# Paired silus, statistics and low parts moved between stages, and rank sums sent to TensorE in fp32, in a two-layer fp32 kernel

### What is the reference?

```python
s = silu(x @ w_gate.T)                       # 2048 x 2752
s = set_to_zero(s, the I/2 smallest |s| of each row)
x = layernorm(x + (s * (x @ w_up.T)) @ w_down.T)

def qlora(x, wq, A, B):                      # wq holds a quarter of the columns, repeated 4 times
    return x @ tile(wq, (1, 4)).T + (x @ A.T @ B.T) * 0.5
g = silu(qlora(x, w1q, a1, b1)); u = qlora(x, w3q, a3, b3)      # rank 2
x = layernorm(x + qlora(g * u, w2q, a2, b2))
```

### What does the change do?

- At the start, 24 transposes of the identity into a bank that is not yet used stand ahead of the first gate, and the eight low parts of block 0's x are made by VectorE, not by GpSimd.
- In the searches of blocks 1 to 3, two weight casts stand amid the four sign sums of a round and two behind them, where three stood amid and one behind.
- In a step of the second layer, the two gate banks now lie side by side, as do the two up banks. One silu and one product of 2 x 512 columns take the place of two of each. The matmuls make both gate banks, then both up banks.
- Block 3's layernorm statistics move from among the steps of the first half to the folding of the tokens ahead of it.
- The rank sums are no longer split into two fp32r parts by VectorE: TensorE takes them, and sel, in fp32, with two matmuls in place of four.
- Some waits become later or finer: low parts of the folded tokens have a semaphore, the low-rank part of x of a half's second block is waited for later, and w13's two low parts are waited for one by one.

The diff:

```diff
--- before.py
+++ after.py
@@ -158,9 +158,6 @@
     with ExitStack() as ctx:
         def sem(name):
             return ctx.enter_context(nc.semaphore(name))
-
-        def bank(name):
-            return ctx.enter_context(nc.psum_tensor(name, [P, 512], F32))
 
         room = 212600
         arena = ctx.enter_context(nc.sbuf_tensor("arena", [P, room], I8))
@@ -255,7 +252,6 @@
         xsl = put("xsl", [P, 2, KQ, TB], F32R)
         lx = put("lx", [P, 2, TB], F32R)
         acc = put("acc", [P, 2, R, TB], F32)
-        accl = sb("accl", [P, 2, R, TB], F32R, 4, offset=at["acc"])
         assert over["at"] <= at["y"]
         over["at"] = at["hTl"]
         hq0h = put("hq0h", [P, CQ, TB], F32R)
@@ -284,13 +280,10 @@
         over["at"] = at["sgn"]
         braw = put("braw", [P, IB], F32)
         assert over["at"] <= at["ident"]
-        over["at"] = at["junkd"]
-        acch = put("acch", [P, R, TB], F32R)
-        assert over["at"] <= at["ident"]
         over["at"] = at["scr"]
         t2s = put("t2s", [P, TB], F32R)
         rest = put("rest", [P, TB], F32)
-        sel = put("sel", [P, R, LR], F32R)
+        sel = put("sel", [P, R, LR], F32)
         assert over["at"] <= at["mags"]
         halves = sb("halves", [P, KH // 2, P], F32, 4, offset=at["rest"])
         b2raw = sb("b2raw", [P, H], F32, 4, offset=at["t2s"])
@@ -304,7 +297,8 @@
         def y_tile(b, t):
             return ya[t // 2][:, t % 2, :] if b % 2 == 0 else y[:, t, :]
 
-        banks = [bank(f"bank{i}") for i in range(8)]
+        psum = ctx.enter_context(nc.psum_tensor("banks", [P, 8, 512], F32))
+        banks = [psum[:, i, :] for i in range(8)]
 
         raw_in = [sem(f"raw_in{i}") for i in range(RING)]
         w13_in = [[sem(f"w13_in{i}{w}") for w in range(2)] for i in range(2)]
@@ -330,6 +324,7 @@
         x1t_done, x1t_ready, t1_done, l_ready = sem("x1t_done"), sem("x1t_ready"), sem("t1_done"), sem("l_ready")
         gg_done, uu_done, s_done, h_done, f_done = (
             sem("gg_done"), sem("uu_done"), sem("s_done"), sem("h_done"), sem("f_done"))
+        xs_ready = sem("xs_ready")
         acc_ready, t2_done, t2_ready = sem("acc_ready"), sem("t2_done"), sem("t2_ready")
         qh_done, ql_done, e_done, e_evac, out_done = (
             sem("qh_done"), sem("ql_done"), sem("e_done"), sem("e_evac"), sem("out_done"))
@@ -550,7 +545,7 @@
 
             def low_gate(b):
                 for i in range(NG):
-                    if i < KH:
+                    if b and i < KH:
                         low_x(b, i)
                     low_gu(gate_at(b), i)
                     if b == 1 and KH <= i < KH + NT:
@@ -597,9 +592,9 @@
                                 fill(part[p0:p0 + n + R, i:i + 1], new[i])
                                 fill(part[p0:p0 + n, i:i + 1], old[i])
                     pool.sem_inc(split_ready, 1)
-                    fill(sel[:, :, :].bitcast(F32), 0.0)
+                    fill(sel[:, :, :], 0.0)
                     for r in range(R):
-                        nc.gpsimd.memset(sel[:, r, :].bitcast(F32).rearrange("p (g k) -> p g k", g=3)[:, :, r:r + 1],
+                        nc.gpsimd.memset(sel[:, r, :].rearrange("p (g k) -> p g k", g=3)[:, :, r:r + 1],
                                          1.0).then_inc(sel_ready, 1)
                 if d >= ND - NW2:
                     e = d - (ND - NW2)
@@ -623,8 +618,6 @@
                 for p in range(PAIRS):
                     if p < PAIRS - 1:
                         low_13(h, p + 1)
-                    if h == 0 and p == 3:
-                        inv_std(NB - 1)
                     if p and ends(p - 1):
                         low_q(h, (p - 1) // 2, 1)
                     if ends(p):
@@ -632,6 +625,7 @@
                 low_q(h, CQ - 1, 1)
 
             low_13(0, 0)
+            inv_std(NB - 1)
             pairs(0)
             inv_std(NB)
             low_13(1, 0)
@@ -689,7 +683,7 @@
                         if b >= 2 and j == 0 and i == KH - 1:
                             turned(b - 1, NJ - 1, 1)
 
-            def search(b, piece, behind=1):
+            def search(b, piece, amid, behind):
 
                 for r in range(ROUNDS):
                     act.wait_ge(probe, ROUNDS * b + r + 1)
@@ -699,7 +693,7 @@
                             ins = nc.scalar.activation(junka[:, :], v[:, t, h * (I // 2):(h + 1) * (I // 2)], ACT.Sign,
                                                        bias=negt[:, t:t + 1], accum_out=ssum[:, t - 2, h:h + 1])
                             st.mark(ins)
-                            if t == 2 or h == 0:
+                            if (t, h) in amid:
                                 piece()
                     st.done()
 
@@ -768,7 +762,7 @@
                 up_0(i)
             evac(0, NJ - 1)
             ahead = iter(range(3, NG))
-            search(0, lambda: up_0(next(ahead)), 2)
+            search(0, lambda: up_0(next(ahead)), ((2, 0), (2, 1), (3, 0)), 2)
             for i in ahead:
                 up_0(i)
 
@@ -795,7 +789,7 @@
                     high_d(b - 1, d)
                 evac(b, NJ - 1)
                 ahead = iter(range(3, ND))
-                search(b, lambda: high_d(b - 1, next(ahead)))
+                search(b, lambda: high_d(b - 1, next(ahead)), ((2, 0), (3, 0)), 2)
                 for d in ahead:
                     high_d(b - 1, d)
                 up(b)
@@ -859,12 +853,11 @@
                         if p == bb == 0:
 
                             act.wait_ge(l_fold, 2 * NT * (h + 1))
-                        for i in range(2):
-                            act.wait_ge(gg_done, 2 * s + i + 1)
-                            if s:
-                                act.wait_ge(h_done, 2 * s + i - 1)
-                            nc.scalar.activation(sg[0:rows, i, :], banks[4 * (s % 2) + 2 * i][0:rows, :], ACT.Silu)\
-                                .then_inc(s_done, 1)
+                        act.wait_ge(gg_done, 2 * (s + 1))
+                        if s:
+                            act.wait_ge(h_done, s)
+                        nc.scalar.activation(sg[0:rows, :, :], psum[0:rows, 4 * (s % 2):4 * (s % 2) + 2, :], ACT.Silu)\
+                            .then_inc(s_done, 1)
                         if bb == 1 and ends(p):
                             high_q(h, p // 2, 0)
                         if bb == 0 and p and ends(p - 1):
@@ -1172,6 +1165,10 @@
                     V.scalar_tensor_tensor(out=w, in0=v[:, t, cols(j)], scalar=tc[:, 0, t:t + 1], in1=w,
                                            op0=ALU.is_ge, op1=ALU.mult).then_inc(u_freed, 1)
 
+            for k in range(KH):
+
+                dve.wait_ge(x_hi, k + 1)
+                V.tensor_tensor(xTl[:, k, :], x_in_place[:, k, :], xTh[:, k, :].bitcast(F32), ALU.subtract).then_inc(x_lo, 1)
             take_gate_0()
             search(0)
             mask_w0(0)
@@ -1211,6 +1208,8 @@
                 dve.wait_ge(x1t_ready, 2 * (i + 1))
                 if b >= 2 and t == 0:
                     dve.wait_ge(uu_done, 4 * PAIRS)
+                if i:
+                    dve.wait_ge(xs_ready, i)
                 st.done()
                 V.tensor_tensor(halves[:], x1T[:, i % 2, 0:KH // 2, :], x1T[:, i % 2, KH // 2:KH, :], ALU.add).then_inc(l_fold, 1)
                 dve.wait_ge(l_fold, i + 1)
@@ -1219,12 +1218,12 @@
                 tt = slice(t * P, (t + 1) * P)
                 step(V.tensor_copy(xsh[:, b % 2, :, tt], xf[:]))
                 st.done()
-                step(V.tensor_tensor(xsl[:, b % 2, :, tt], xf[:], xsh[:, b % 2, :, tt].bitcast(F32), ALU.subtract))
+                V.tensor_tensor(xsl[:, b % 2, :, tt], xf[:], xsh[:, b % 2, :, tt].bitcast(F32), ALU.subtract).then_inc(xs_ready, 1)
 
             def low_rank_x(b):
 
                 dve.wait_ge(t1_done, NT * (b + 1))
-                bank, x = banks[(1, 5, 7, 7)[b]], lx[0:LX, b % 2, :]
+                bank, x = banks[(1, 7, 7, 7)[b]], lx[0:LX, b % 2, :]
                 st.done()
                 step(V.tensor_copy(x, bank[0:LX, :]))
                 step(V.tensor_scalar(rest[0:LX, :], bank[0:LX, :], split_x[0:LX, 0:1], None, ALU.mult))
@@ -1238,12 +1237,11 @@
 
                 s, c, rows = number(h, p, bb), p // 2, rows_of(p // 2)
                 st.done()
-                for i in range(2):
-                    dve.wait_ge(uu_done, 2 * s + i + 1)
-                    dve.wait_ge(s_done, 2 * s + i + 1)
-                    V.tensor_tensor(h2[0:rows, i, :], banks[4 * (s % 2) + 2 * i + 1][0:rows, :], sg[0:rows, i, :], ALU.mult)\
-                        .then_inc(h_done, 1)
-                dve.wait_ge(h_done, 2 * s + 2)
+                dve.wait_ge(uu_done, 2 * (s + 1))
+                dve.wait_ge(s_done, s + 1)
+                V.tensor_tensor(h2[0:rows, :, :], psum[0:rows, 4 * (s % 2) + 2:4 * (s % 2) + 4, :], sg[0:rows, :, :], ALU.mult)\
+                    .then_inc(h_done, 1)
+                dve.wait_ge(h_done, s + 1)
```

(75 more changed lines are left out.)

### Where does the old version spend its time?

How to read it: one execution, slowest core, us unless ns; L and a number is a source line. 1 busy time by engine, 2 the same in 40 slices (tenths; PEclk the granted TensorE clock), 3 DMA queues, 4 the chain that set the end, 5 groups by cost and what they waited for, 6 DMA issues and landing times. The chain is left out here.

```text
span 1974.8 us, 24842 instructions
## 1 busy us (share of the span) xinstructions
PE 1930.6 (98%) x9296; PEld 1614.9 (82%) x9296; DVE 1235.4 (63%) x1826; ACT 736.4 (37%) x1228; POOL 924.7 (47%) x754
## 2 busy tenths in 40 slices
PE   8999999999999999999999999999999999999998
PEld 6897978978889898888988978889788777887776
DVE  0147975689864336896622589764017999569973
ACT  4346444563333336523243472322242242113302
POOL 6446894445546544554464445445581342013310
PEclk9999999999999999999999999999999999999999
DMA  4333332234334333434243324335432132212212
GB/s 138 92 101 91 107 117 84 89 96 139 101 120 136 92 89 103 138 97 133 82 138 93 100 96 139 123 97 157 154 121 85 39 122 88 82 45 76 96 43 85
DMA packets 102115, 203.68 MB, mean 103 GB/s; under 512 B 11492, under 2 KB 27876, under 8 KB 100688
## 3 DMA queue, kind: packets, MB, share of 16 engines
q1 hardware_dynamic: 97384, 185.28, 29.9%
q10 hardware_dynamic: 4608, 16.78, 2.1%
HBM read 185.24 MB, written 16.78 MB: 102 GB/s over the span
## 5 line engine op out<-in xcount | busy, mean ns | idle before, releaser
L520 POOL TENSOR_TENSOR wl<-w_in_place,wh 128x512 fp32r<-128x512 f32 (+2 forms) x552 | 705.5, 1281 | 646.3 <-ACT wh L652 645.9
L652 ACT CAST wh<-w_in_place 128x512 fp32r<-128x512 f32 (+2 forms) x560 | 328.5, 589 | 779.6 <-DMA w_in_place<-in_wu 298.6
L1348 PE MATMUL bank<-wh,xTh 128*128 128x512 f32 (+2 forms) x1536 | 567.9, 370 | 15.5 <-POOL wl L520 12.8
L1349 PE MATMUL bank<-wl,xTh 128*128 128x512 f32 (+2 forms) x1536 | 564.7, 368 | 0.0
L1350 PE MATMUL bank<-wh,xTl 128*128 128x512 f32 (+2 forms) x1536 | 564.6, 368 | 0.0
L1348 PEld LDWEIGHTS bank<-wh,xTh 128*128 128x128 f32 x1536 | 289.2, 188 | 58.7 <-issue 11.9
L1350 PEld LDWEIGHTS bank<-wh,xTl 128*128 128x128 f32 x1536 | 289.2, 188 | 40.7
L1349 PEld LDWEIGHTS bank<-wl,xTh 128*128 128x128 f32 x1536 | 289.4, 188 | 39.6
L1348 PE MATMUL bank<-wh,hTh 128*128 128x512 f32 x672 | 264.0, 393 | 4.8 <-POOL wl L520 4.7
L1349 PE MATMUL bank<-wl,hTh 128*128 128x512 f32 x672 | 261.7, 389 | 0.0
L1350 PE MATMUL bank<-wh,hTl 128*128 128x512 f32 x672 | 261.6, 389 | 0.0
(11 more groups left out here) (145 smaller groups left out, 2193.5 us busy)
## 6 DMA issues: line engine op xcount, KB each, us to landing
w_in_place<-in_wd SPq DMA_DIRECT2D x176, 256.0 KB, 2.6
w_in_place<-in_wg SPq DMA_DIRECT2D x128, 256.0 KB, 2.6
w_in_place<-in_wu SPq DMA_DIRECT2D x128, 256.0 KB, 2.6
w_in_place<-in_w SPq DMA_DIRECT2D x54, 256.0 KB, 2.8
x_in_place<-in_xT SPq DMA_DIRECT2D x32, 256.0 KB, 3.7
y<-in_xtok SPq DMA_DIRECT2D x4, 2048.0 KB, 9.1
x<-y ACTq DMA_DIRECT2D x16, 512.0 KB, 4.1
xa<-x SPq DMA_DIRECT2D x16, 512.0 KB, 4.3
```

Of the source, the lines that this page charges most:

```text
L520: nc.gpsimd.tensor_tensor(lo, landed, hi.bitcast(F32), ALU.subtract).then_inc(done, 1)
L652: nc.scalar.copy(hi, piece).then_inc(hi_done, 1)
L1348: nc.tensor.matmul(dst, ah, bh, start=start, stop=False)
L1349: nc.tensor.matmul(dst, ah, bl, start=False, stop=False)
```

### How fast was the old version?

| | |
|---|---|
| median of 3 runs | 1978.39 us (1976.66 to 1978.97) |
| profiled execution, time | 1976.56 us |
| profiled execution, span | 1974.8 us |
| mean granted TensorE clock | 0.995 |
| PE busy | 1930.6 us (98%) |
| VectorE (DVE) busy | 1235.4 us (63%) |
| GpSimd (POOL) busy | 924.7 us (47%) |
| ScalarE (ACT) busy | 736.4 us (37%) |

### What happened to the run time?

Change in run time: -0.27%.

The changed kernel takes 1972.64 us (median of 7 runs, 1969.57 to 1974.59) against 1977.51 us before (7 runs, 1976.11 to 1978.97). The ratio is 0.9973, with a 95% interval of 0.9961 to 0.9984: about 5 us faster, where 14.5 us were forecast. The profiled execution has a span of 1971.4 us (before 1974.8 us) and a mean granted clock of 0.997.

What follows compares the result with a forecast made beforehand. TensorE, busy for 98% of the span, was taken to set the time, so only its idle stretches and slow matmuls could be won. Savings of 6 + 6.5 + 3 + 1 - 1.8, about 14.5 us, gave 1964 us, between 1958 and 1972 us.

Steps and rivals of the forecast that it cites:

- The moved cast: In the searches of blocks 1 to 3, one more weight cast behind the sign sums: counted at nothing.
- The statistics: Block 3's layernorm statistics, moved from the first half's steps to the folding, where slack was expected: about 6 us saved.
- 6 + 3: First half: 6 us saved by moving the statistics, about 3 us at its end without split and waits.
- The end of the second half: Second layer: without the rank sums' split, TensorE's waits for product and t2s, and slow matmuls, 6.5 us saved.
- The fp32 sums: Rank sums on TensorE: 0.9 us more per block; two blocks already netted, the others cost 1.8 us.
- The start: First matmul, at 8.04 us before: transposes may hold it until about 9 us, then full clock at once; 1 us saved.
- The feared cost: Second layer: wide silu and later product lengthen 44 steps by 0.4 us, 18 us, ending at 1982 us; slower: chance 0.04.

### Why was the prediction wrong?

The direction was right, the size was not: about 5 us (ratio 0.9973) in place of 14.5 us.

**The moved cast was counted at nothing, without a reason, and cost 9 us: this is the main cause of the small gain.** (A cast is ScalarE's copy of a piece of weights as its high part; GpSimd then subtracts it to get the low part, and TensorE needs both.) With the casts alone put back, the kernel took 1961.8 us, 0.9929 of the time before on the same chip, where the change has 0.9973: 8.7 us less (11.7 us less in the three down stages beside the searches, in the profiled executions). In the search for each row's threshold, ScalarE's sums of signs, between which the casts lie, did end sooner: VectorE's wait for them fell from 1.45 to 1.07 us a round. But two casts behind the signs mean two low parts by GpSimd, one right behind the other, in the same stretch in which VectorE works out the next threshold with short operations. An operation of eight columns with two inputs in SBUF, begun while GpSimd runs, ends when GpSimd's 1.3 us operation ends. One such case per round became two. The round went from 11.03 to 11.64 us: +1.0 us for the second held-up operation, -0.4 us for the earlier signs.

One round before the change, from one named threshold (negt) to the next, and GpSimd's low part in it:

```profile
387.06 0.17 DVE L947 TENSOR_SCALAR negt<-tc 128x4 f32<-128x4 f32 x1
...
394.79 0.16 DVE L957 TENSOR_TENSOR sadd<-ssum 128x2 f32<-128x2 f32 x1 [1.45 <-ACTq L706]
...
396.88 0.17 DVE L982 TENSOR_TENSOR hc<-hc,qa 128x8 f32<-128x8 f32 x1
...
398.09 0.17 DVE L947 TENSOR_SCALAR negt<-tc 128x4 f32<-128x4 f32 x1
```

```profile
395.45 1.29 POOL L520 TENSOR_TENSOR wl<-w_in_place,wh 128x512 fp32r<-128x512 f32 x1 [0.87 <-ACT wh L652]
```

The same after the change, with two low parts in one line of the view:

```profile
406.34 0.17 DVE L940 TENSOR_SCALAR negt<-tc 128x4 f32<-128x4 f32 x1
...
413.69 0.16 DVE L950 TENSOR_TENSOR sadd<-ssum 128x2 f32<-128x2 f32 x1 [1.07 <-ACTq L700]
...
415.79 1.15 DVE L975 TENSOR_TENSOR hc<-hc,qa 128x8 f32<-128x8 f32 x1
...
417.98 0.17 DVE L940 TENSOR_SCALAR negt<-tc 128x4 f32<-128x4 f32 x1
```

```profile
414.36 2.55 POOL L515 TENSOR_TENSOR wl<-w_in_place,wh 128x512 fp32r<-128x512 f32 x2 [0.84 <-ACT wh L646]
```

All 15 distances between thresholds in the three searches changed this way, from 11.03 to 11.10 us before to 11.64 to 11.76 us after.

That matters since ScalarE casts four pieces of weights a round and TensorE takes 48 matmuls for them, 0.227 us apart, 10.9 us in all. A round of 11.03 us nearly feeds it. A round of 11.64 us leaves TensorE idle by 0.7 us each time, some 4 us in each of three searches. Two runs show that it is the length of the round, and not the uneven order of the casts. With the old order and rounds of 11.64 us made by three idle multiplications, the kernel took 7.7 us more than with the old order alone. With the new order and the second low part put off until the threshold was named, rounds took 10.66 us and the kernel 1957.6 us, ratio 0.9913, the fastest of all by its middle value (the interval overlaps that of the old order alone).

The Trainium skill, page "SBUF — State Buffer", section "Who interferes with whom", says that a VectorE instruction with two SBUF inputs contends with a GpSimd instruction that reads SBUF, and that the one that comes second waits for the whole of the other. This trace agrees: 0.15 us where GpSimd's operation is just ending, 1.25 us when begun 0.05 us behind one's start, over at the same time as it.

**The statistics: right.** I expected 6 us from moving them, and the 22 steps of the first half went from 134.8 to 128.7 us, the same as the second half. The turning and folding ahead of them took no longer. With the statistics alone put back the kernel took 1979.4 us, ratio 1.0022: 9.7 us above the change. That is more than 6 us. In its trace 5.1 us lie in the steps and 2.5 us at the end of that half, which a later VectorE also makes worse; the other 2 us were not placed. Of the change's own 9.3 us, 6.1 us lie in the steps and 3.2 us at the end of that half, where the sum had 6 + 3.

**The end of the second half: the mechanism half right, the size wrong.** I took 6.5 us for it, from TensorE's waits for VectorE's last product and for t2s (the rank sums brought together), the split of the rank sums, and slow matmuls, which would all go. It gave 2.9 us. The wait of 1.72 us for the product went. But VectorE still begins its last product 4.7 us after the steps' last matmuls (1890.36 less 1885.7), because its step is still longer than TensorE's: its 22 products of this half span 131.6 us, TensorE's 22 steps 128.7 us, so that it falls 2.9 us behind on the way. So t2s still came 1.72 us late, and the matmuls behind it were still slow. I had expected the wide product (1.23 us in place of 1.29 us) to keep VectorE from falling behind, and that was not enough. The slow matmuls are not there every time, though. Of six kernels with the same code at this end, each traced once, two have them (the changed kernel and the one with the second low part put off): from the last step's matmuls to the same down matmul, 140 further on, these two took 36.6 and 36.9 us. The other four took 34.4 to 35.0 us, with a granted clock of 1.00 there. The kernel before took 39.4 us, so this end gives 4.4 to 5.0 us without slow matmuls and 2.5 to 2.8 us with them, below 6.5 us either way.

**The fp32 sums: right.** From the first of them to the second matmul behind them TensorE took 2.00 us (1890.47 to 1892.47), where the four fp32r matmuls before the change took 1.20 us (1895.37 to 1896.57). The two other blocks each show the same 0.8 us, with 0.9 us expected. The working behind the 0.9 us was loose, as four times the 0.27 us of a 128-column matmul is 1.1 us and not 0.9 us for one of 512. Putting the split back cost 3.2 us in time, with intervals that overlap.

**The start: right in kind, too small.** I expected the transposes to hold up the first matmul until 9 us. They ran in 4.16 us, all 24, and were over at 5.8 us, before the first weights were ready. So TensorE began at 7.12 us in place of 8.04 us and also at full clock, and 3.0 us were saved, not 1 us. With transposes and low parts put back together it began at 7.53 us, with matmuls 0.43 us apart, and 2.3 us of the 3.0 us were lost.

**The feared cost did not come.** The strongest way to a slower kernel was that the wide silu and product lengthen each step by 0.4 us. The second half's steps, which held no statistics in either kernel, took 128.7 us after 128.8 us.

The sum with the measured terms, 9.3 + 2.9 + 3.0 + 2.25 (the two up stages) less 1.6 and less 11.6 for the searches, is 4.25 us. The difference of the two profiled executions is 3.35 us, that of the medians about 5 us. Of the 0.9 us between sum and executions, 0.5 us are two waits at the start of block 3's down stage (-1.1 and +1.6 us), and 0.4 us are not explained singly. Two stretches of TensorE at 1.2 GHz (granted clock 0.83 over 10 us) cost 1.6 us each and cancel here: one near 194 us before the change, one near 1404 us after it, each behind a wait of 2.4 us for GpSimd's low part. The first is there in six of the eight traces and the second in two; with one trace of each kernel it is not shown whether they belong to the kernel or to the execution. What gave 1.1 us at each of two up stages, and what changed the waits at block 3's down stage, was not tested.

### What carries over to other kernels?

When work is shifted on one engine, follow what it triggers one engine further: a cast is followed by a low part on GpSimd, and the question is which short, dependent operations of VectorE will then run under it. Where a loop of one engine paces the supply of another, compare its period with what the other takes for one supply (here 11.03 and 11.64 us against 10.9 us): what lengthens the period costs little up to that line and is paid in every round above it. With rounds of 10.66 us TensorE's 48 matmuls took 10.88 us in most rounds, with rounds of 11.64 us they took 11.60 to 11.65 us in most. And a saving on an engine whose step is still longer than TensorE's does not end the wait behind it.

### What did the runs show of the hardware?

A VectorE operation on 8 columns, normally 0.15 to 0.17 us, took 1.17 to 1.25 us when it began just behind a GpSimd subtraction of 512 columns, and ended with it to within 0.03 us, in every round of the three searches of the changed kernel.

In the same trace it was not two inputs alone that were held up. In the search of block 0, a TENSOR_SCALAR with one input of 2 columns, begun under a GpSimd subtraction or product of 512 columns, took 1.22 us in place of 0.17 us, three times of three. A TENSOR_REDUCE (0.14 to 0.18 us), a MAX8 of 16 columns (0.18 us) and a RECIPROCAL (0.18 us) begun under one took no longer than elsewhere.

The 24 transposes of 128 columns ran in 4.16 us from 1.63 us on, 0.17 us each, and the first fp32r matmuls of 512 columns at 7.12 us were already at the pace of the full clock (0.23 us apart). Without them, and with the low parts of x back on GpSimd, the first matmuls, from 7.53 us, were 0.43 us apart. That is the pace that they have at the end of the second half, where the granted clock of the changed kernel reads 0.50 from 1899 to 1902 us (0.63 us long, 0.43 us apart), though the granted clock of the first 10 us reads 1.00 without the transposes as well.
